# Constants on GpSimd's queue, one semaphore for each tile of x, and reordered instruction lists

**Profiler page.** The page is one execution under the profiler, slowest core; times in us unless marked ns, Lnnn a source line. Parts: engine busy times, 40 slices in busy tenths (PEclk is TensorE's granted clock), DMA queues, the critical chain, the costliest instruction groups (busy, mean ns, idle before and its releaser), DMA issues.

```text
span 76.1 us, 1033 instructions; the slowest of 8 cores (73.3 to 76.1 us)
## 1 busy us (share of the span) xinstructions
PE 68.7 (90%) x340; PEld 53.4 (70%) x340; DVE 48.8 (64%) x152; ACT 22.7 (30%) x38; POOL 9.8 (13%) x18
## 2 busy tenths in 40 slices
PE   3993199999999999999999999999999999999920
PEld 1330189999889745894946448878888888999900
DVE  4340982459095998299053773639899949989470
ACT  0340335573859595332608433000200000000000
POOL 0030299300000000000000003002100303004000
PEclk9999857999999999999999999999999999999999
DMA  0884049999920000000000000000000000004444
GB/s 11 253 176 143 6 140 402 285 294 260 309 84 0 0 9 0 0 0 0 0 0 0 0 0 9 0 0 0 0 0 0 0 0 0 0 0 144 135 148 138
DMA packets 3223, 5.61 MB, mean 74 GB/s; under 512 B 457, under 2 KB 2706, under 8 KB 3090
## 3 DMA queue, kind: packets, MB, share of 16 engines
q1 hardware_dynamic: 2498, 4.94, 21.2%
q10 hardware_dynamic: 720, 0.60, 2.7%
HBM read 4.49 MB, written 1.05 MB: 73 GB/s over the span
## 4 chain that ended last, share of the span: by engine, by line
PE 82%; DMA 8%; DVE 2%; ACTq 1%; DVEq 1%; ACT 1%; issue 1%
PE ps_bank L855 23%; PE ps_bank L895 23%; PE ps_bank L833 9%; DMA x_sb<-x 8%; PE ps_bank L796 6%; PE ps_bank L945 5%; PE ps_bank L821 3%; PE ps_bank L803 2%; PE ps_bank L869 2%; PE ps_bank L961 1%; PE ps_bank L956 1%; DVE x_sb L677 1%; PE ps_bank L913 1%; PE ps_bank L1007 1%; PE ps_bank L971 1%; PE ps_bank L930 1%
## 5 line engine op out<-in xcount | busy, mean ns | idle before, releaser
L855 PE MATMUL ps_bank<-xm,w_sb 128*128 128x256 f32 (+1 forms) x60 | 18.8, 453 | 0.0
L895 PE MATMUL ps_bank<-w_sb,hm 128*128 128x256 f32 (+1 forms) x80 | 17.7, 380 | 0.0
L895 PEld LDWEIGHTS ps_bank<-w_sb,hm 128*128 128x128 f32 (+1 forms) x80 | 15.1, 190 | 2.1
L855 PEld LDWEIGHTS ps_bank<-xm,w_sb 128*128 128x128 f32 x60 | 10.9, 190 | 4.7 <-issue 3.8
L833 PE MATMUL ps_bank<-xn 128*128 128x257 f32 (+1 forms) x32 | 7.2, 382 | 2.8 <-ACT xn L316 2.8
L833 PEld LDWEIGHTS ps_bank<-xn 128*128 128x128 f32 x32 | 6.0, 225 | 4.1 <-ACT xn L316 3.3
L530 DVE SCALAR_TENSOR_TENSOR hm<-chosen,late_sb,ps_bank 128x512 f32<-128x512 bf16 (+1 forms) x10 | 7.1, 740 | 1.6 <-ACT ps_bank L348 1.6
L348 ACT ACTIVATE ps_bank<-ps_bank,early_sb 128x512 f32<-128x512 f32 (+1 forms) x10 | 6.4, 652 | 4.2 <-PE ps_bank L855 4.1
L1014 PE MATMUL ps_bank<-warm 128*128 128x512 bf16 x13 | 5.2, 584 | 1.2 <-DVE warm L696 1.2
L290 POOL TENSOR_TENSOR z_rstd<-z_var,minus_half 128x2 f32<-128x2 f32 x4 | 3.4, 858 | 19.3 <-DVE z_var L664 19.3
L476 DVE SCALAR_TENSOR_TENSOR xm<-xnT,early_sb,xm 128x256 f32<-128x256 f32 (+1 forms) x6 | 3.3, 570 | 3.9 <-ACT xm L329 3.9
(11 more groups left out here) (111 smaller groups left out, 93.4 us busy)
## 6 DMA issues: line engine op xcount, KB each, us to landing
attn_w_sb<-attn_w SPq DMA_DIRECT2D x1, 1280.0 KB, 9.4
late_sb<-late SPq DMA_DIRECT2D x1, 768.0 KB, 11.2
out<-x_sb SPq DMA_DIRECT2D x3, 256.0 KB, 2.9
w_sb<-w SPq DMA_DIRECT2D x1, 640.0 KB, 4.8
x_sb<-x ACTq DMA_DIRECT2D x4, 128.0 KB, 5.9
x_sb<-x SPq DMA_DIRECT2D x4, 128.0 KB, 3.7
w_sb<-w SPq DMA_DIRECT2D x1, 512.0 KB
out<-x_sb SPq DMA_DIRECT2D x2, 128.0 KB, 1.8
```

The lines of the kernel that those rows point to most:

```text
L855: last = mm(ps_h[n][:, toks], w1_sb[:, c, chunk(j)], xm[:, c, GT * g + PT * first:GT * g + PT * (first + pairs)], start=(c == 0), stop=(c ...
L895: last = mm(ps, hm[0:r, g, j, toks], w2_sb[0:r, j, :], start=(j == 0), stop=(j == LAST))
```

**Old kernel.**

| what | before |
|---|---|
| time, median of 3 runs | 78.61 us (78.07 to 78.88) |
| the profiled execution | 77.91 us; span of its slowest core 76.1 us |
| busy | TensorE 68.7 us (90%), VectorE 48.8 us, ScalarE 22.7 us, GpSimd 9.8 us |
| the chain that ended last | PE 82%, DMA 8% (`x_sb<-x`), VectorE 2% (line 677, `combine`, 1%) |
| TensorE idle before line 833 | 2.8 us, waiting for `xn` of line 316 |
| the value row (line 930) in the chain | 0.86 us |
| the constants, ScalarE's queue | 73.0 KB; the issue of tile 3 follows theirs by 0.49 us |

**Reference program.**

```python
def reference(x, ...):
    xn = layernorm(x)                                   # 1024 x 256 on each core
    # attention without softmax, 32 heads of 8
    q, k, v = split(xn @ Wqkv.T + b)
    ctx = (q @ k.T) @ v                                 # per head
    attn = groupnorm(ctx over (head_dim, tokens)) @ out_w.T + out_b
    # nine paths, one chosen for each token
    xm = k0 * xn[t-1] + k1 * xn[t] + k2 * xn[t+1]
    paths = (xm @ W1[p] + b1[p]) @ W2[p] + b2[p]        # 256 -> 64 -> 256, p = 0..8
    choice = argmax(tanh(xm @ Wo1 + bo1) @ Wo2 + bo2)
    ffn = layernorm(xn + paths[choice]) * gamma + beta
    return x + attn + ffn
```

**Patch.** The constants go out on GpSimd's queue instead of ScalarE's. Each tile of x has its own semaphore, and VectorE takes the statistics tile by tile. The warm-up has 19 matmuls instead of 13. The lists of all four compute engines are reordered; the operations in them are the same.

```diff
-WARM = 13
+WARM = 19
...
-        x_in = [sem(f"x_in{p}") for p in range(PAIRS)]
+        x_in = [sem(f"x_in{t}") for t in range(TILES)]
...
             for p in range(PAIRS):
-                sp.dma_start(x_sb[:, 2 * p, :], x_dram[p][:, 0, :]).then_inc(x_in[p], 16)
-            sp.wait_ge(x_in[2], 32)
+                sp.dma_start(x_sb[:, 2 * p, :], x_dram[p][:, 0, :]).then_inc(x_in[2 * p], 16)
+            sp.wait_ge(x_in[5], 16)
...
+            pool.dma_start(early_sb[:, :], early).then_inc(early_in, 16)
             pool.wait_ge(half_made, 1)
             x_pow(0)
+            normalise_odd(0)
             x_pow(1)
-            normalise_odd(0)
             normalise_odd(1)
...
                 for p in range(PAIRS):
-                    act.dma_start(x_sb[:, 2 * p + 1, :], x_dram[p][:, 1, :]).then_inc(x_in[p], 16)
-                    if p == 0:
-                        act.dma_start(early_sb[:, :], early).then_inc(early_in, 16)
+                    act.dma_start(x_sb[:, 2 * p + 1, :], x_dram[p][:, 1, :]).then_inc(x_in[2 * p + 1], 16)
...
-            def x_statistics(p):
-                dve.wait_ge(x_in[p], 32)
-                for t in (2 * p, 2 * p + 1):
-                    last = nc.vector.bn_stats(x_stats[:, t, :], x_sb[:, t, :])
-                after["x", p] = done(last)
+            def x_statistics(t):
+                dve.wait_ge(x_in[t], 16)
+                after["x", t] = done(nc.vector.bn_stats(x_stats[:, t, :], x_sb[:, t, :]))
...
             x_statistics(0)
+            x_statistics(1)
             x_variance(0)
-            x_statistics(1)
+            x_statistics(2)
+            x_statistics(3)
             x_offset(0)
             x_variance(1)
-            x_statistics(2)
+            x_statistics(4)
+            x_statistics(5)
             x_offset(1)
+            x_statistics(6)
             x_variance(2)
-            x_statistics(3)
+            x_statistics(7)
             x_variance(3)
             x_offset(2)
             x_offset(3)
...
             query_columns()
-            mask(3)
+            feature_means()
+            choose(1)
+            quadratic()
+            deviations()
+            feature_spread()
             mask(4)
-            choose(1)
-            feature_means()
-            deviations()
             mask(5)
             mask(6)
             mask(7)
-            quadratic()
-            feature_spread()
+            path_rows(0)
+            path_rows(1)
...
             z_moments(3)
             add_attention(1)
+            combine(3)
             add_attention(2)
-            combine(3)
...
             warm_up()
+            transposes(0)
             gram_tile(0)
             gram_tile(1)
-            transposes(0)
             gram_tile(2)
+            transposes(1)
             gram_tile(3)
             gram_tile(4)
-            transposes(1)
+            transposes(2)
             gram_tile(5)
             gram_tile(6)
             gram_tile(7)
-            transposes(2)
             hidden(0, 0, 1)
+            token_spread()
             transposes(3)
-            token_spread()
...
+            hidden(4, 0, 1)
             route(0)
+            hidden(4, 1, 1)
             gram_queries_values()
-            hidden(4, 0, 1)
             value_row()
-            hidden(4, 1, 1)
             keys_values()
```

More of the change, by code:

```diff
@@ L404, in _ @@
             normalise_even(1)
-            normalise_even(2)
             transposed(0)
             center(0, 0, 1)
+            normalise_even(2)
             center(0, 1, 1)
@@ L415, in _ @@
             center(2, 0, 2)
-            router(0)
             center(2, 1, 2)
             gram_lower()
+            router(0)
             attention_high(0)
@@ L421, in _ @@
             bias(1)
+            bias(2)
+            bias(3)
             choices(0)
-            bias(2)
-            attention_high(1)
             copy_queries_values()
-            bias(3)
             bias(4)
@@ L429, in _ @@
             router(1)
+            bias(5)
+            choices(1)
+            bias(6)
             turned_map()
-            choices(1)
-            bias(5)
-            bias(6)
             bias(7)
@@ L436, in _ @@
             bias(9)
+            attention_high(1)
             output_matrix()
@@ L450, in link @@
                 dve.wait_ge(dve_done, done(ins))
-            def x_statistics(p):
-                dve.wait_ge(x_in[p], 32)
-                for t in (2 * p, 2 * p + 1):
-                    last = nc.vector.bn_stats(x_stats[:, t, :], x_sb[:, t, :])
-                after["x", p] = done(last)
+            def x_statistics(t):
+                dve.wait_ge(x_in[t], 16)
+                after["x", t] = done(nc.vector.bn_stats(x_stats[:, t, :], x_sb[:, t, :]))
             def x_variance(p):
-                dve.wait_ge(dve_done, after["x", p])
+                dve.wait_ge(dve_done, max(after["x", 2 * p], after["x", 2 * p + 1]))
                 dve.nop(nofuse=True)
@@ L726, in _ @@
             mix_left(0, 0, 1)
+            mix_right(0, 0, 1)
             mix_left(0, 1, 1)
-            mix_right(0, 0, 1)
             mix_right(0, 1, 1)
-            identity()
+            mix_left(1, 0, 1)
             token_sum()
-            mix_left(1, 0, 1)
             mix_left(1, 1, 1)
+            centre_gram()
             mix_right(1, 0, 1)
@@ L736, in _ @@
             mix_left(2, 0, 2)
-            centre_gram()
-            key_bias()
+            mix_right(2, 0, 2)
             mix_left(2, 1, 2)
+            mix_right(2, 1, 2)
+            identity()
+            row_biases()
             choose(0)
-            mix_right(2, 0, 2)
-            attention_low(0)
-            row_biases()
             mask(0)
@@ L746, in _ @@
             mask(2)
+            mask(3)
+            attention_low(0)
+            key_bias()
             value_mean()
-            path_rows(0)
-            mix_right(2, 1, 2)
             head_blocks()
             query_columns()
-            mask(3)
+            feature_means()
[3 more added lines that the diff above has]
+            feature_spread()
             mask(4)
-            choose(1)
-            feature_means()
-            deviations()
             mask(5)
@@ L759, in _ @@
             mask(7)
-            quadratic()
-            feature_spread()
+            path_rows(0)
+            path_rows(1)
             mask(8)
+            mask(9)
             head_variance()
             group_norm()
-            path_rows(1)
+            attention_low(1)
+            attention_row()
             z_rows(0)
             z_moments(0)
[L768 to L772, removed]
             z_rows(1)
             z_moments(1)
+            combine(0)
+            combine(1)
+            matrix_low()
             z_rows(2)
             z_moments(2)
-            combine(1)
             combine(2)
@@ L1033, in _ @@
             hidden(0, 1, 1)
+            gram_transpose()
             hidden(1, 1, 1)
-            gram_transpose()
             hidden(2, 1, 1)
@@ L1039, in _ @@
             hidden(3, 1, 1)
+            hidden(4, 0, 1)
             route(0)
+            hidden(4, 1, 1)
             gram_queries_values()
-            hidden(4, 0, 1)
             value_row()
-            hidden(4, 1, 1)
             keys_values()
             hidden(5, 0, 2)
+            means()
             maps()
-            means()
+            head_average()
             scores(1)
+            quadratic_form()
             hidden(6, 0, 2)
             route(1)
-            head_average()
-            quadratic_form()
             hidden(7, 0, 2)
+            head_spread()
             hidden(8, 0, 2)
             hidden(9, 0, 2)
-            head_spread()
             ffn(0, 0)
@@ L1060, in _ @@
             output_row()
-            output_map()
             ffn(1, 0)
             ffn(1, 1)
+            output_map()
             ffn(2, 0)
```

**Effect.** The edit saved 4.8% of the run time.

The changed kernel takes 74.9 us against 78.73 us for the kernel before: ratio 0.952, 95% interval 0.944 to 0.960, or 3.8 us off.

What follows compares the result with a forecast made beforehand. It took the time as set by when TensorE's nearly gapless work, from the first Gram matmul on, starts and how fast it runs. Terms of 0.4, 1.3 and 0.3 us made 2.0 us off 78.6 us: 76.6 us, range 75.4 to 78.0 us.

Steps and rivals of the forecast that it cites:

- the late tile: Head, second pair of x tiles: constants off ScalarE's queue let tile 3 issue about 0.5 us earlier, 73 KB fewer ahead; 0.4 us.
- The clock: Head, TensorE: 3.4 us at half speed shrink by up to 1.7 us, the statistics chain gives some back; 1.3 us off.
- The gap's length: Between warm-up and first real matmul: six more warm-up matmuls cut 2.85 us to about 1.3 us, and the clock stays up.
- The end: End of VectorE's list: the last pair is combined ahead of pair 2's attention sum, off the final chain; 0.3 us off.
- The middle: From the Gram matmuls to `ffn`: the forecast's sum held no gain or loss here, 0 us.
- The feared waits: TensorE's stream, behind value row and late mask: three waits of a microsecond each give 79.6 us; slower by over 1%: 0.09.

**Why the forecast had the direction right and half of the size.**

**The main cause is the constants leaving ScalarE's queue.** That edit alone took the kernel from 78.59 to 75.88 us, 2.7 of the 3.8 us, and in its profile the clock stayed at 1.00 on all eight cores until the last Gram matmul had ended. With the constants behind tile 1 in that queue, tile 3 landed late, and the statistics of the second pair started at 6.0 to 7.7 us; in the changed kernel they start at 4.6 to 5.8 us, and in the kernel with this edit alone at 4.9 to 6.3 us. The offset of pair 0, which stands behind those statistics in VectorE's list in both kernels, follows them. The last Gram matmul ended at 17.21 us on the slowest core before, at 14.95 us after, and at 14.2 to 14.9 us on all cores with this edit alone.

**The step that failed: the late tile was counted at 0.4 us, and it cost 1.0 to 1.2 us.** The forecast counted the issue slot (0.5 us) and 73 KB fewer ahead, less something for shared engines. On a core with a clock of 1.00 and the constants still in ScalarE's queue (the kernel before with 19 warm-up matmuls alone) the last Gram matmul ended at 15.92 us; with the constants moved alone it ended at 14.89 us on the slowest core: 1.0 us, and 1.2 us with the 0.15 us by which x was already less late on the first of these cores than in the kernel before. The profile's tables of queues (packets, MB, share) and of issues (KB each, median us to landing) of the slowest core, before and then after, show more than an issue slot and some bytes:

```profile
q10 hardware_dynamic: 720, 0.60, 2.7%
x_sb<-x ACTq DMA_DIRECT2D x4, 128.0 KB, 5.9
early_sb<-early ACTq DMA_DIRECT2D x1, 73.0 KB, 3.2
```

```profile
q10 hardware_dynamic: 576, 0.52, 2.3%
q0 software_dynamic: 32, 0.07, 1.0%
x_sb<-x ACTq DMA_DIRECT2D x4, 128.0 KB, 4.8
early_sb<-early POOLq DMA_DIRECT2D x1, 73.0 KB, 5.1
```

ScalarE's queue (q10) moved 720 packets before and 576 after, so the constants took 144, as many as one 128 KB tile (576 / 4). Without them its tiles landed a median 4.8 us after their issue instead of 5.9 us, beside the issue slot; the constants themselves landed later, 5.1 us after their issue instead of 3.2 us, and SyncE's tiles took 4.6 instead of 3.7 us. That the count of packets and not the bytes sets the delay was not tried by itself. The Trainium skill, in "DMA: Bandwidth & Descriptors" (Queues, rings and completion order), says that each transfer engine takes the descriptors of one ring in order and turns between the rings packet by packet; the two queue tables and the earlier tile agree with that.

**The clock: the size was right on the profiled core, the cause was not.** The forecast gave 1.3 us to a clock kept up by six more warm-up matmuls. The price was 1.1 to 1.3 us: with 19 warm-up matmuls alone a core with x 0.15 us less late and a clock of 1.00 ended its Gram matmuls at 15.92 instead of 17.21 us. But that edit alone gave at best a ratio of 0.982, in the two of its four executions in which no core's mean clock was below 0.987, and in its profile, which is not one of the two, one of eight cores lost part of the clock in the head. With the constants moved, 13 warm-up matmuls kept it from falling to 0.50 in the head on all cores of the two profiles, and the changed kernel with 13 instead of 19 took 74.3 us, no slower than with 19. The two edits mend the same loss, so their gains do not add; and 19 matmuls reach to 8.38 us, past the 7.52 us at which the first pair is ready.

**The gap's length was the wrong measure.** The forecast held that a shorter gap keeps the clock. With the constants moved alone one core stood idle for 2.69 us and stayed at 1.00, as core 1 did before through 2.10 us; before, core 7 lost the clock with a gap of 1.67 us and core 2 with one of 1.75 us. Nor did it fall in these gaps: core 2's matmuls had run again since 8.06 us when its clock fell at 9.0 us, and core 7's since 8.57 us when its clock fell at about 10.4 us. Two of core 7's stretches after its gap (the clock is the third number from the right):

```profile
9.00:10.00 1.00, 0.81 (x5) 0.57 (x4) 0.85 (x6) 0.60 (x1) 1.00 (x3) 1.00 0.86 271
...
11.00:12.00 1.00, 1.00 (x5) 0.91 (x4) 0.17 (x2) 0.89 (x2) 1.00 (x2) 0.50 0.97 262
```

The length of the gap alone did not decide it; what did, and so why moving the constants keeps the clock, is not shown. The Trainium skill, in "TensorE: Matmul & The Clock Gate" (What's actually happening), says that the window of the monitor behind this clock is "free-running" and does not reset when the kernel starts; the cores that kept and lost it at odds with their gaps are in keeping with that, though no run here shows the window itself.

**The end: the mechanism was right, 0.3 us was too little; it gave 0.6 us.** VectorE had 1.22 us of waiting ahead of `add_attention(2)`, and `combine(3)` took 0.87 us behind it. Moved into the wait, with the constants moved too, it made the stretch from TensorE's end 2.66 to 2.94 us instead of 3.41 to 4.15 us. The forecast did not measure that wait.

**The middle: neither loss nor zero.** The feared waits in TensorE's stream came at 0.1 us each, not at 1 us: the group behind the value row took 0.98 us instead of 0.89 us, and two late hidden tiles 3.54 instead of 3.43 us. From the chain of waits of the changed kernel:

```profile
29.82 0.98 PE ps_bank L957 x8
...
40.12 3.54 PE ps_bank L856 x8
```

On the whole the stretch from the Gram matmuls to `ffn` is 0.26 us shorter; which of the moves did it was not tried.

So the terms on the profiled cores were 1.0 (late tile), 1.3 (clock, with the 0.15 us), 0.6 (end) and 0.3 us (middle), where the forecast had 0.4, 1.3, 0.3 and 0: 3.2 against 2.0 us. The median fell by 3.8 us, since the profiled execution of before was 0.8 us quicker than its median, and that of the changed kernel 0.2 us; which term holds these 0.6 us is not shown.

**What to carry to other kernels.**

A small load in the middle of a queue of tiles can cost the next tile more than its bytes suggest: here 73 KB in as many packets as a 128 KB tile started the second pair's statistics 1.1 to 1.4 us later. Give it a queue of its own if its reader can wait. Two remedies for one loss (an earlier start, a longer warm-up) are to be counted once. An engine's wait near the end of its list is room for work that stands behind it: look there before asking how long the last chain is.

**What had not been expected of the hardware.**

73 KB in 128 rows took 144 packets on ScalarE's queue and 32 on GpSimd's. A core kept TensorE's clock at 1.00 through 2.69 us of idle time, and others with idle times of 1.67 and 1.75 us fell to 0.50, 1.9 and 0.9 us after their matmuls had started again.
